# A fused attention and mixture-of-experts block: one expert tile moved between transposition and logits, routing steps and final sums placed elsewhere

### What is the reference?

```python
mod = (silu(c) @ wmod).reshape(16, 6, 1, 128)
sa, ca, ga, sb, cb, gb = (mod[:, i] for i in range(6))
ga, gb = (sign(g) * max(abs(g), 0.25) for g in (ga, gb))    # sign(0) is 1
h = layernorm(x) * (1 + ca) + sa
q, k, v = relu(h @ Wq.T + bq), relu(h @ Wk.T + bk), h @ Wv.T + bv
a = sigmoid(h @ Wa.T + ba)
wk = k * exp(reverse_cumsum(log(a + 1e-6)))
scores = tril(q @ wk.T)
x = x + ga * (scores @ v) / (scores.sum(-1) + 1e-6)
h = layernorm(x) * (1 + cb) + sb
w, idx = top_k(h @ Wg.T + bg, 2)                             # 8 experts
comb = (one_hot(idx) * softmax(w)[..., None]).sum(1)
y = relu(h @ W1[e].T + b1[e]) @ W2[e].T + b2[e]              # 128 -> 256 -> 128, each expert e
x = x + gb * sum_e(comb[:, e] * y[e])
```

### What does the change do?

In periods 2 to 7 one unit moves out of slot 1 (in periods 2 and 3 it is one of four) into slot 2, and its output layer runs behind the logits. On VectorE the slot numbers of a group are computed directly behind its routing, before the units of slot 3; on TensorE the counts that they need come behind the second unit of slot 3 instead of at its end. Group 6's counts go to bank_a instead of bank_e, and the last attention values do not wait for its slots. The sums of groups 0 and 1 are finished on VectorE behind slot 1 and stored three slots behind their weighing. For the sums behind units 62 and 76 the four weighings are spread over four units, the finish comes behind the fourth of them, and the store three or four units later.

```diff
--- before.py
+++ after.py
@@ -77,7 +77,7 @@
 
 
 
-PLAN = ((0, 0, 0, 0), (0, 0, 0, 0), (0, 4, 0, 4), (0, 4, 0, 3), (4, 4, 0, 4), (4, 4, 0, 3), (4, 4, 0, 4), (4, 4, 0, 3))
+PLAN = ((0, 0, 0, 0), (0, 0, 0, 0), (0, 3, 1, 4), (0, 3, 1, 3), (4, 3, 1, 4), (4, 3, 1, 3), (4, 3, 1, 4), (4, 3, 1, 3))
 WARM = (10, 10, 8, 16)
 SLOT_COUNT = len(WARM)
 
@@ -87,9 +87,17 @@
 FINALS = {(5, 0): 0, (7, 0): 1}
 FINALS_BEHIND = {62: 2, 76: 3, 85: 4, 89: 5, 91: 6}
 
+STORED_BEHIND = {69: 2, 83: 3, 86: 4, 90: 5}
+
 LEARNT = {1: 0, 3: 1, 5: 2, 7: 3}
 
+COUNTS_BEHIND = 1
+
 BIAS_T, BIAS_MM = 64, 67
+
+
+def unit_is_tile(u):
+    return UNITS[u].expert is None
 
 
 def units_of(period, slot):
@@ -534,11 +542,11 @@
                 nc.scalar.activation(share[:, g, 0, :], gap[:], ACT.Sigmoid).then_inc(shares_done, 1)
                 nc.scalar.activation(share[:, g, 1, :], gap[:], ACT.Sigmoid, scale=-1.0).then_inc(shares_done, 1)
 
-            def weigh_first(g):
+            def weigh_first(g, tiles=range(J)):
                 act.wait_ge(gathered[g % 2], 16 * (gathers_before(g) + J * K))
                 if finals_order.index(g):
                     act.wait_ge(part2_done, J * finals_order.index(g))
-                for j in range(J):
+                for j in tiles:
                     nc.scalar.activation(part1[:, j, :], yg[:, g % 2, j, 0, :], ACT.Copy,
                                          scale=share[:, g, 0, j:j + 1]).then_inc(part1_done, 1)
 
@@ -579,14 +587,17 @@
                         for q in prefetched(u):
                             take_rows(q)
                     relu_of(u)
-                    if u - 1 in FINALS_BEHIND:
-                        store_final(FINALS_BEHIND[u - 1])
-                    if u in FINALS_BEHIND:
-                        weigh_first(FINALS_BEHIND[u])
+                    if u in STORED_BEHIND:
+                        store_final(STORED_BEHIND[u])
+                    for first, g in FINALS_BEHIND.items():
+                        if unit_is_tile(first) and first <= u < first + J:
+                            weigh_first(g, range(u - first, u - first + 1))
+                        elif u == first:
+                            weigh_first(g)
                 if (period, slot_no) in FINALS:
                     weigh_first(FINALS[period, slot_no])
-                if (period, slot_no - 1) in FINALS:
-                    store_final(FINALS[period, slot_no - 1])
+                if (period, slot_no - 3) in FINALS:
+                    store_final(FINALS[period, slot_no - 3])
 
             act.wait_ge(mod_ready, 2)
             h1_of(0)
@@ -741,8 +752,9 @@
                 c, half = CHUNK_OF[g], g % 2
                 second, n = g != CHUNKS[c][0], J * (CHUNKS[c].index(g) + 1)
                 dve.wait_ge(count_mm, g + 1)
-                total = bank_e[:, E * J:E * J + E]
-                ranks = bank_e[:, 0:E * J].rearrange("p (e j) -> p e j", e=E)
+                bank_n = bank_a if g == DENSE - 1 else bank_e
+                total = bank_n[:, E * J:E * J + E]
+                ranks = bank_n[:, 0:E * J].rearrange("p (e j) -> p e j", e=E)
                 nc.vector.tensor_tensor(over[:, :, 0:n], total.unsqueeze(2).to_broadcast([P, E, n]),
                                         full_tiles[:, 0:n].unsqueeze(1).to_broadcast([P, E, n]), ALU.is_gt).then_inc(tiles_step, 1)
                 dve.wait_ge(tiles_step, TILE_STEPS[g] + 1)
@@ -890,8 +902,9 @@
                         take_combT()
                     if u == BIAS_MM + 1:
                         start_sums()
-                    if u in FINALS_BEHIND:
-                        finish(FINALS_BEHIND[u])
+                    for first, g in FINALS_BEHIND.items():
+                        if u == first + (J - 1 if unit_is_tile(first) else 0):
+                            finish(g)
 
             def finish_in(period, slot_no):
                 if (period, slot_no) in FINALS:
@@ -962,23 +975,23 @@
                 shift_of(p)
                 if p + 2 < G:
                     measure_in(p + 2)
-                finish_in(p, 0)
                 ffn(p, 1)
                 flush()
                 if p + 1 < G:
                     mask_scores(p + 1)
                 if p + 2 < G:
                     normalise_in(p + 2)
+                finish_in(p, 0)
                 ffn(p, 2)
                 flush()
                 route(p)
-                ffn(p, 3)
                 if p == DENSE:
                     combine_weights()
                 else:
                     slots_of(p)
                     if p == CHUNKS[CHUNK_OF[p]][-1]:
                         experts_of(CHUNK_OF[p])
+                ffn(p, 3)
             ffn(G, 0)
             flush()
 
@@ -1037,7 +1050,7 @@
                 pe.wait_ge(v_done, BG * (g + 1))
                 if g:
                     pe.wait_ge(h2_done, g)
-                    pe.wait_ge(slot_done, g)
+                    pe.wait_ge(slot_done, g if g < DENSE else g - 1)
                 for b, ps in enumerate((bank_d, bank_e)):
                     pe.wait_ge(s_masked, BG * g + b + 1)
                     mm(ps[:, 0:D + 1], scores[:, b, 0:P], v[:, b * JB, 0:D + 1])
@@ -1066,10 +1079,13 @@
 
             def counts_of(g):
                 half = g % 2
+                bank_n = bank_a if g == DENSE - 1 else bank_e
                 pe.wait_ge(so_far_done, g + 1)
-                mm(bank_e[:, 0:E * J], ones_bf[:], so_far[:, half, :, 0:J], stop=False)
-                mm(bank_e[:, 0:E * J], earlier[:], member[:, half, :, 1:], start=False)
-                mm(bank_e[:, E * J:E * J + E], ones_bf[:], so_far[:, half, :, J]).then_inc(count_mm, 1)
+                if g == DENSE - 1:
+                    pe.wait_ge(s_masked, BG * G)
+                mm(bank_n[:, 0:E * J], ones_bf[:], so_far[:, half, :, 0:J], stop=False)
+                mm(bank_n[:, 0:E * J], earlier[:], member[:, half, :, 1:], start=False)
+                mm(bank_n[:, E * J:E * J + E], ones_bf[:], so_far[:, half, :, J]).then_inc(count_mm, 1)
 
             def transpose_comb():
                 pe.wait_ge(comb_done, 1)
@@ -1194,8 +1210,12 @@
                         transpose_comb()
                     if u == BIAS_MM:
                         biases_of_dense()
+                    if period < G and period != DENSE and slot_no == 3 and u == units_of(period, 3)[COUNTS_BEHIND]:
+                        counts_of(period)
                 if period < G and not any(PLAN[period]):
                     keep_warm(WARM[slot_no])
+                    if slot_no == 3:
+                        counts_of(period)
 
             def modulation(i, chunks):
                 for at, chunk in enumerate(chunks):
@@ -1253,8 +1273,6 @@
                 if p + 2 < G:
                     transpose_in(p + 2)
                 ffn(p, 3)
-                if p != DENSE:
-                    counts_of(p)
             ffn(G, 0)
             flush()
```

### What did one profiled run look like?

One profiled execution on the slowest core, in us unless ns is written; L12 is line 12 of the kernel. 1 busy time (PEld: TensorE's weight loads), 2 busy tenths in 40 slices (PEclk: granted clock), 3 DMA queues, 4 the chain that ended last, 5 costly groups with the idle time before them and its releaser, 6 DMA issues.

```text
span 268.5 us, 4883 instructions
## 1 busy us (share of the span) xinstructions
PE 227.8 (85%) x1500; PEld 189.2 (70%) x1500; DVE 157.1 (59%) x666; ACT 132.2 (49%) x349; POOL 131.8 (49%) x150
## 2 busy tenths in 40 slices
PE   6777989698898788989896999868598897999971
PEld 5353886577776667878885789767497896876751
DVE  2682878688649868463996571567234324153566
ACT  2222263344574565566565566517625576554530
POOL 7100114838605627476572077728770577247740
PEclk9987999999999999998999799799959999999998
DMA  6779961339502249993325999304399954313122
GB/s 183 283 248 324 363 202 63 116 99 286 189 0 90 92 133 314 315 317 105 103 81 165 300 333 319 94 20 168 108 320 347 341 164 126 110 49 90 49 79 78
DMA packets 52985, 48.10 MB, mean 179 GB/s; under 512 B 4552, under 2 KB 48352, under 8 KB 52960
## 3 DMA queue, kind: packets, MB, share of 16 engines
q1 hardware_dynamic: 44560, 37.86, 43.5%
q0 software_dynamic: 3584, 7.35, 9.5%
q10 hardware_dynamic: 4816, 2.58, 3.4%
HBM read 16.74 MB, written 14.43 MB: 116 GB/s over the span
## 4 chain that ended last, share of the span: by engine, by line
PE 49%; DVE 13%; issue 12%; ACT 10%; POOL 9%; DMA 4%; SPq 1%; POOLq 1%; ACTq 0%; DVEq 0%
PE hidden L989 12%; PE y L989 11%; PE bank_b L989 7%; PE bank_e L989 4%; POOL yg L460 4%; ACT xn L518 3%; POOL h_slots L448 3%; ACT h2T L496 3%; PE bank_c L989 2%; PE bank_c L1109 2%; PE bank_a L989 2%; DVE part L848 2%; PE bank_d L989 2%; PE bank_d L1051 2%; ACT relu L561 2%
## 5 line engine op out<-in xcount | busy, mean ns | idle before, releaser
L448 POOL DMA_INDIRECT h_slots<-h,slot x56 | 57.1, 1019 | 57.5 <-issue 57.1
L561 ACT ACTIVATE relu<-hidden,wst 128x128 f32<-128x128 f32 x168 | 52.3, 369 | 38.0 <-PE hidden L989 37.9
L460 POOL DMA_INDIRECT yg<-y_slots,slot x56 | 54.3, 970 | 33.4 <-DMA y_slots<-yq 17.2
L989 PE MATMUL y<-wall,relu 128*128 (+1 forms) x408 | 64.5, 291 | 4.4 <-ACT relu L561 2.8
L989 PEld LDWEIGHTS y<-wall,relu 128*128 128x128 f32 x408 | 54.9, 198 | 14.8 <-issue 7.0
L989 PE MATMUL hidden<-xgT,wst 128*128 128x128 f32 x336 | 55.2, 292 | 2.0 <-issue 1.3
L989 PEld LDWEIGHTS hidden<-xgT,wst 128*128 128x128 f32 x336 | 47.9, 207 | 2.9 <-issue 1.8
L830 DVE TENSOR_TENSOR yq<-y,wst 128x512 f32<-128x512 f32 (+1 forms) x19 | 12.5, 658 | 29.4 <-PE y L989 23.2
L435 POOL TENSOR_TENSOR rstd<-var_eps,half_power 128x4 f32<-128x4 f32 x8 | 8.3, 1039 | 26.6 <-DVE var_eps L635 26.5
L568 ACT ACTIVATE relu<-hidden,column_data 128x512 f32<-128x512 f32 x16 | 11.0, 687 | 12.3 <-PE hidden L989 12.3
L518 ACT ACTIVATE xn<-x_all,shift,rstd 128x128 f32<-128x128 f32 x32 | 13.1, 484 | 7.3 <-DVE shift L703 6.0
(11 more groups left out here) (157 smaller groups left out, 384.8 us busy)
## 6 DMA issues: line engine op xcount, KB each, us to landing
wst<-wall SPq DMA_DIRECT2D x84, 193.0 KB
xg<-h_slots SPq DMA_DIRECT2D x18, 256.0 KB, 3.7
y_slots<-yq SPq DMA_DIRECT2D x18, 256.0 KB, 3.8
h_slots<-zeros SPq DMA_DIRECT2D x2, 1536.0 KB, 10.5
x_all<-x_dram SPq DMA_DIRECT2D x8, 256.0 KB, 7.5
rows<-gate_rows SPq DMA_DIRECT2D x8, 256.0 KB, 7.6
out_dram<-x_all ACTq DMA_DIRECT2D x7, 256.0 KB, 2.5
wall<-w1t_dram SPq DMA_DIRECT2D x1, 1024.0 KB, 6.8
```

Source lines behind the costliest of these rows:

```text
L448: nc.gpsimd.indirect_dma_start(h_slots[c % 2], bass.IndirectOffsetOnAxis(ap=slot[:, g, j, k:k + 1], axis=0), h2[:, g % 4, j, :], None).the ...
L460: nc.gpsimd.indirect_dma_start(yg[:, g % 2, j, k, :], None, y_slots[c], bass.IndirectOffsetOnAxis(ap=slot[:, g, j, k:k + 1], axis=0)).then ...
L561: last = nc.scalar.activation(relu[:, u % 2, hb, 0:P], ps[:, hb * P:(hb + 1) * P], ACT.Relu, bias=staged[:, hb:hb + 1])
L989: return nc.tensor.matmul(dst, lhsT, rhs, start=start, stop=stop)
```

### How long did it take before?

| what | value |
|---|---|
| time, median of 3 runs | 268.45 us (268.31 to 270.79) |
| profiled execution: its own time, its span | 270.74 us, 268.5 us |
| TensorE busy | 227.8 us (85%) |
| VectorE busy | 157.1 us (59%) |
| ScalarE busy | 132.2 us (49%) |
| GpSimd busy | 131.8 us (49%) |
| chain that ended last: PE, DVE, issue, ACT, POOL | 49%, 13%, 12%, 10%, 9% |

### What was expected?

It took TensorE's chain of waits as the bound up to the last dense stage, then GpSimd's gathers beside the dense experts. Terms summed to 10.6 us, less 2.1 us: 268.45 - 8.5 = 260.0 us, range 256.5 to 264.5.

### Faster or slower?

Run time went down by 3.7%.

The changed kernel takes 259.93 us (median of 4 runs) against 268.39 us before. The ratio of the undisturbed runs is 0.9633 (95% interval 0.9553 to 0.9712), so the kernel is 3.7% faster.

What follows compares the result with a forecast made beforehand.

Steps and rivals of the forecast that it cites:

- The tile between transposition and logits: TensorE's wait for h2T before the logits, six periods: a tile's hidden layer fills about 0.45 us each, 2.7 us won.
- The slot wait: Attention values waiting for slots in three places, 3.6 us: earlier counts and no wait for group 6 win 3 us.
- The sums of groups 0 and 1: Periods 5 and 7, ScalarE waiting to store a finished group before normalising x2: storing three slots later wins 2.5 us.
- the way to a slower kernel: Periods 5 and 7: VectorE's 2.7 us finish delays routing; with slower ScalarE and late rows, near 270 us; slower chance 0.02.
- The weighings behind units 62 and 76: ScalarE standing still after a relu until VectorE finishes the group: spreading wins 1.2 us at each place, 2.4 us.
- The deduction of a fifth: Taken off the 10.6 us sum for gains coming back as the next wait: 2.1 us.
- The tail: After the last expert tile's store: GpSimd's sixteen gathers beside eight dense experts, 237.99 to 258.54 us, not shorter, only earlier.
- The clock as the rival: Follow-ups' rival, absent from the prediction: main gain is three 1.2 GHz stretches instead of five after 60 us; no chance given.

### Why was the prediction right?

The prediction was 260.0 us, and 259.93 us was measured. The path was right: TensorE's waits set the pace up to the last dense stage, and closing them made the kernel faster. That the two numbers agree within 0.1 us is partly luck. The median holds one run of 264.33 us, and by the ratio the gain was 9.9 us instead of the 8.5 us forecast; of the terms one was far too large, one too small, and the two on finished sums came out differently from place to place.

**Main cause.** TensorE sets the pace up to the last dense stage, and holes in which it waited for a neighbour were closed. The largest is the wait of the attention values for the slot numbers: with the slot part (counts and slot numbers computed earlier, group 6 in another bank and its wait dropped) put into the kernel before, alone, the time falls by 2.4% (ratio 0.9764, interval 0.9694 to 0.9835); taken out of the changed kernel, the ratio goes from 0.9633 to 0.9762. With it taken out, the stretches from the logits of periods 2, 4 and 6 to the next values take 10.12, 10.12 and 10.11 us, in the changed kernel 9.23, 9.23 and 7.96 us: 3.9 us, all at the full clock. Second come the sums of finished groups, on which ScalarE had stood still: alone they bring 2.2% (0.9780, 0.9699 to 0.9861). The two intervals overlap, so that the slots come first is shown by what the whole change loses without each part (1.3% without the slots, 0.8% and 0.7% without one or the other part on sums), as a tendency and not beyond the intervals.

**The tile between transposition and logits** was to win 0.45 us in each of six periods, 2.7 us. This term failed in size: without this part the kernel was only 0.25% slower, 0.7 us. The wait for h2T did shrink, from 6.7 to 4.0 us. The stretch ahead of the transposition became 1.0 us shorter in five of the six periods, but from the logits to the next values periods 2 and 4 took 9.23 us instead of 8.60 us, and period 6 7.96 us instead of the 6.82 us that the slot part alone had. The output layer of the moved tile now lies there, and more is lost than its 0.45 us: the net is 0.4 us in period 2 and nothing in period 6. In period 6 TensorE waits 1.1 us for a relu ahead of y in the changed kernel and 0.5 us in the kernels with the slots or the sums alone; that ScalarE's extra relu makes this wait is likely and was not tested by itself.

**The slot wait** was put at 3.0 us of 3.6 us. It was 3.9 us in the stages, in full. I had left out what followed from it: in period 3 the normalised x2 was ready 0.6 to 1.0 us sooner, and with earlier slot numbers the rows of chunk (1, 2) are scattered earlier, so that TensorE's wait of 1.1 us for them in period 4 is gone when the slot part alone is put into the kernel before (load issued at 96.94 us instead of 101.07 us, values to transposition 13.62 us instead of 14.73 us). The three together are 5.6 us of the 6.3 us that this part brings alone.

**The sums of groups 0 and 1**, 2.5 us predicted: 2.4 us in the traces and 2.1 us by the ratios, when this part is undone. The split was not foreseen: 2.1 us in period 5 and 0.2 us in period 7. With all tiles of slot 1 left in place, as in the kernel before, the move is no gain in period 5 at all: 1.2 us are won before the transposition and 1.65 us lost behind the logits, where TensorE waits 2.5 us for a relu that stands behind the late routing. That was the mechanism that I had named as the way to a slower kernel, and it is real. With the tile moved as well this wait is 0.5 us, and without that move, the rest of the change kept, 2.4 us.

**The weighings behind units 62 and 76**, 2.4 us predicted. I had read ScalarE as standing still from 205.31 to 208.76 us before. Its timeline shows less:

```profile
205.19 1.28 ACT L542 ACTIVATE part<-yg,share 128x128 f32<-128x128 f32 x4
206.36 0.62 ACT L561 ACTIVATE relu<-hidden,wst 128x128 f32<-128x128 f32 x2
208.76 1.14 ACT L561 ACTIVATE relu<-hidden,wst 128x128 f32<-128x128 f32 x4 [1.78 <-PE hidden L989]
```

It weighed until 206.47 us and did one more relu, and stood still for the 1.78 us behind that. The spread weighings are worth 4.0 us over both places where the gathered rows are there in time (from the hidden layer of unit 64 to that of unit 83 21.24 us instead of 25.26 us with the parts on sums alone). In the changed kernel's profiled execution the same stretch took 26.21 us, no less than the 25.00 us with the spread taken out. The rows were not there:

```profile
194.77 0.40 ACT L550 ACTIVATE part<-yg,share 128x128 f32<-128x128 f32 x1 [1.92 <-DMA yg<-y_slots,slot]
195.08 0.61 ACT L569 ACTIVATE relu<-hidden,wst 128x128 f32<-128x128 f32 x2
195.74 0.92 PE L1002 MATMUL bank_b<-wall,relu 128*128 x4 [1.68 <-ACT relu L569]
...
197.31 1.06 PE L1002 MATMUL hidden<-xgT,wst 128*128 128x128 f32 x4
...
214.19 0.40 ACT L550 ACTIVATE part<-yg,share 128x128 f32<-128x128 f32 x1 [1.57 <-DMA yg<-y_slots,slot]
```

This is the changed kernel's timeline. ScalarE waits 1.92 us for group 2's gathered rows, the next relu comes late, TensorE waits 1.68 us for it and then works at half the clock. The chain of waits of the changed kernel shows who sets the pace there (start and length in us):

```profile
190.36 4.39 DMA yg<-y_slots,slot
...
195.08 0.62 ACT relu L569 x2
195.74 0.92 PE bank_b L1002 x4
...
201.75 0.70 DVE x_all L867
202.45 0.44 issue
202.89 0.95 POOL yg L468
...
211.64 2.52 DMA yg<-y_slots,slot
...
214.49 0.61 ACT relu L569 x2
```

Up to 194.75 us and again from 202.89 to 214.16 us it runs over GpSimd's gathers. The link between the two is not sure: the chain takes the sum of group 2 (x_all) as what released the gather at 202.89 us, but by the program this gather waits for the sum of group 1, done long before, and for the stored results of its chunk. The last of these stores was issued at 196.70 us; its landing is not in the trace, so what released the gather stays open. TensorE's half of the kernel has become quicker, GpSimd's eight scatters and eight gathers in a row have not.

**The deduction of a fifth.** 2.1 us were taken off for new waits, for three reasons: more work on ScalarE between transposition and logits, VectorE finishing a group shortly before a routing, and rows of a chunk that come late. The parts bring 0.9764 and 0.9780 alone, which would multiply to 0.955; both together without the tile measured 0.9658, so 1.1% or 2.9 us are lost between them, with intervals nearly as wide. Two new waits are seen. One is that for the gathered rows, which I had not named. The other fits the first reason: TensorE's wait for a relu ahead of y grew from 2.8 to 6.1 us. The third is not in this trace, but near: with the sums of groups 0 and 1 undone the values of period 4 began 1.2 us sooner, and TensorE waited 0.7 us for rows of chunk (1, 2). So the size was right in part by luck.

**The tail** was right: sixteen gathers in 19.6 us before and after, only earlier. It does not hang on GpSimd alone. In the changed kernel the chain of waits runs over TensorE's dense experts from 220.80 to 247.77 us; the weighing of the last gathered rows began at 248.60 us and VectorE's sum of them at 249.05 us, right behind its step for the seventh dense expert at 248.99 us. The two ends meet within 0.1 us, so shorter gathers alone would have gained less than that.

**The clock as the rival.** Between the values of period 2 and the last gathers the profiled execution of the kernel before had five stretches at 1.2 GHz and that of the changed one three, which looks like a cause of its own. It is not the main one. A stretch of 3.4 us at half the clock can cost 1.7 us at most, and 0.8 to 1.0 us is what it cost where the same stage was traced with and without one (10.30 against 9.50 us from logits to values behind periods 4 and 2 of the kernel before, 9.87 against 8.98 us behind period 6 there and with the sums alone, 9.71 against 8.70 us behind period 3 of the changed kernel and with its sums of groups 0 and 1 undone). By these prices two stretches fewer are about 2 us, an estimate, and at most 3.4 us of the 9.6 us. In the kernels with one part put in alone the granted clock was nearly that of the kernel before (means of the runs in the ratios 0.950 with the slots and 0.947 with the sums, against 0.945); by the difference of these means the clock can hold at most 1.4 of their 6.3 us and 0.5 of their 5.9 us, an estimate. It is otherwise with three of the kernels with one part taken out: without the tile part, the sums of groups 0 and 1, or the spread, the mean was 0.943 to 0.951 against 0.962 in the changed kernel, with six low stretches in each profiled execution. Their losses of 0.7 to 2.1 us may be clock in part or in whole, and these parts rest on the stages at the full clock.

### What carries over to other kernels?

A wait that stands last on the pacing engine, in the same place in every period, can be won in full (here 3.9 us in the stages, for a total wait of 3.6 us); a hole filled with other work gives back only what that work does not push elsewhere, so look at the stage behind the hole too. Put the readers of a slow gather as late as its data need: a consumer that a faster kernel reaches earlier starts to wait for the data itself (here 1.92 and 1.57 us on ScalarE). And when several holes on one engine are closed, look for the engine with a queue without holes (here GpSimd with eight scatters and eight gathers, mostly 1.25 us each, in a row), because the next wait can come from there.

### What was not expected of the hardware?

The granted clock fell to 1.2 GHz in the middle of a well filled kernel, again and again. Windows of the kernel before and then of the changed kernel (length, then busy us and instruction count of PE, PEld, DVE, ACT and POOL, then granted clock, DMA share, GB/s):

```profile
120.00:123.50 3.50, 3.50 (x20) 3.50 (x18) 1.37 (x12) 2.94 (x10) 2.59 (x4) 0.51 0.66 189
195.00:202.00 7.00, 6.49 (x29) 5.80 (x29) 2.14 (x18) 2.05 (x9) 4.73 (x5) 0.51 1.01 323
```

```profile
138.00:141.50 3.50, 3.50 (x18) 3.50 (x18) 2.99 (x19) 1.31 (x3) 0.00 (x0) 0.51 0.76 243
196.00:199.50 3.50, 3.50 (x19) 3.16 (x19) 0.92 (x2) 1.70 (x6) 0.00 (x0) 0.51 1.01 340
```

TensorE is busy throughout most of these. Two can be followed to a place where it had waited: that of 120 us behind the 1.1 us wait ahead of the logits at 118.04 us, that of 196 us right behind the 1.68 us wait for a relu. The Trainium skill, TensorE: Matmul & The Clock Gate, Part 1, says that the clock is gated by how busy the array has been recently; the rows agree in that these two falls come behind waits. Which of several like waits is followed by one changed between kernels with the same order of work there (at 120 us before, but not behind the logits of period 2), and this is a likely source of the scatter of 257.7 to 264.3 us in the changed kernel's runs (the granted clock was 0.942 in the longest of them and 0.961 to 0.963 in the others); that was not tested.

The gather of the changed kernel that was issued at 190.36 us landed 4.39 us later, and the DMA engines were at a share of 1.07 in that time; the one at 211.64 us took 2.52 us, at a share of 0.37. The Trainium skill, Trainium Kernel Development and Optimization, section Key Constraints, says that DMAs of the sync, scalar and GpSimd queues run on the same 16 engines and interleave; the longer landing beside a full DMA share agrees with it.
